# Cross-attention scores from folded query and key weights, and one bank for both router products

## The diff under test

With q = Wq x + bq and k = Wk c + bk, a score is x' Wq' Wk c + (bq' Wk) c + x' Wq' bk + bq' bk. The change computes the product of the two weights once, in round 0 (`fold`), puts it where the query weights were, and takes the context itself in place of the keys. The term bq' Wk becomes the bias of the query (`neg_w`). The last two terms are constant along a row of the scores: they are taken from one-column products of the normed input with Wq' bk (`row_constants`, eight products of one column in bank `rq`), get the last term added on VectorE, and enter the bias of the exponential in a second small operation on VectorE. The two router products of a round, 64 columns each, go to one bank, with one reduction and one negation on VectorE for both. The names in the ring of sums change with this: `kx0`, `kx1` and one `route` go, `rq` comes after `qx1`.

```diff
@@ -95,11 +95,13 @@
     s1, s2, s3, s4 = (n in stages for n in (1, 2, 3, 4))
     last = s3 and not s1 and not s2
     turns = [["rT0", "rT1"] * s4, ["xnT0", "xnT1"] * s1, ["keyT"] * s4, [], [], [], [], ["pT0", "pT1"] * s3, [], ["qT3"] * s1]
-    sums = [["gvar", "kx0", "kx1", "vx0"] * s3, ["route0", "route1"] * s4 + ["wo0", "wo1"] * s3, ["qa0", "qb0"] * s1,
-            ["kv0"] * s1 + ["qx0", "qx1"] * s3, ["qa1"] * s1 + ["x0", "x1"] * s3, ["qb1"] * s1 + ["x2", "x3"] * s3,
+    sums = [["gvar", "vx0"] * s3, ["route"] * s4 + ["wo0", "wo1"] * s3, ["qa0", "qb0"] * s1,
+            ["kv0"] * s1 + ["qx0", "qx1", "rq"] * s3, ["qa1"] * s1 + ["x0", "x1"] * s3, ["qb1"] * s1 + ["x2", "x3"] * s3,
             ["kv1"] * s1, ["vx1"] * s3, ["h0"] * s3, ["gmean"] * s2 + ["h1"] * s3]
+    if stages == (1, 2):
+        sums[0] = ["small", "fold"]
     if last:
-        sums[0], sums[1] = ["gvar", "kx0", "kx1"], ["wo0", "wo1", "vx0", "route0", "route1"]
+        sums[0], sums[1] = ["gvar"], ["wo0", "wo1", "vx0", "route"]
     for s in range(UNITS + 2):
         if s2 and 1 <= s <= UNITS:
             turns[s] += [f"dT{s - 1}{h}" for h in range(2)]
...
@@ -494,28 +499,33 @@
                 ps, freed = filled(act, ring, name)
                 nc.scalar.copy(dst, ps.rearrange("p (a b) -> p a b", a=dst.shape[1])).then_inc(freed, 1)
-            def context_key(n):
-                ps, freed = filled(act, sums, f"kx{n}")
-                nc.scalar.activation(kx[:, n, :], ps, ACT.Identity, bias=col[:, KB + n:KB + n + 1]).then_inc(freed, 1)
+            def fold():
+
+                ps, freed = filled(act, sums, "fold")
+                nc.scalar.copy(wx_sb[:, 0, :, :], ps.rearrange("p (a b) -> p a b", a=TT)).then_inc(freed, 1)
             def query(n):
+                if rd.first(3) and n == 0:
+                    act.wait_ge(folded, 3)
                 ps, freed = filled(act, sums, f"qx{n}")
-                nc.scalar.activation(qx[:, n, :], ps, ACT.Identity, bias=neg_qb[:, n:n + 1], scale=-1.0).then_inc(freed, 1)
+                nc.scalar.activation(qx[:, n, :], ps, ACT.Identity, bias=neg_w[:, n:n + 1], scale=-1.0).then_inc(freed, 1)
             def context_weights(q):
                 if rd.first(3) and q == 0:
                     act.wait_ge(spare_done, 16)
                 act.wait_ge(xmax, (r - 1) * 4 + (q + 1))
                 bank, _ = sums[f"x{q}"]
-                nc.scalar.activation(pr[:, q, :], psum[:, bank, :], ACT.Exp, bias=lowx[:, q:q + 1], scale=-1.0,
+                nc.scalar.activation(pr[:, q, :], psum[:, bank, :], ACT.Exp, bias=biasx[:, q:q + 1], scale=-1.0,
                                      accum_out=denx[:, q:q + 1]).then_inc(free[bank], 1)
-            def route(t):
-                act.wait_ge(rmax_in, (r - 2) * TT + (t + 1))
-                bank, _ = sums[f"route{t}"]
-                nc.scalar.activation(pexp[:, t, :], psum[:, bank, 0:EXPERTS], ACT.Exp, bias=rnm[:, t:t + 1],
-                                     scale=1.0, accum_out=rden1[:, t:t + 1]).then_inc(free[bank], 1)
+            def route():
+                act.wait_ge(rmax_in, r - 1)
+                bank, _ = sums["route"]
+                for t in range(TT):
+                    ins = nc.scalar.activation(pexp[:, t, :], psum[:, bank, t * EXPERTS:(t + 1) * EXPERTS], ACT.Exp,
+                                               bias=rnm[:, t:t + 1], scale=1.0, accum_out=rden1[:, t:t + 1])
+                ins.then_inc(free[bank], 1)
             def unit(s, between=None):
...
@@ -529,8 +539,8 @@
                     turned(s - 1)
             def gap0():
-                if s3:
-                    context_key(0)
+                if rd.key == 0:
+                    fold()
             def gap2():
                 if s4:
@@ -550,16 +560,13 @@
             if "a" in part:
                 unit(0, gap0)
-                if s3:
-                    context_key(1)
                 if s4:
                     halves(turns, "rT0", rT[:, 0:2, :])
                     halves(turns, "rT1", rT[:, 2:4, :])
                 if s3:
                     halves(sums, "vx0", vx[:, 0:2, :])
                 if s4:
-                    route(0)
-                    route(1)
+                    route()
                 if s1:
                     halves(turns, "xnT0", xnT[:, 0:2, :])
                 unit(1)
...
@@ -752,8 +759,7 @@
             def choose():
-                emptied(dve, sums, "route0")
-                emptied(dve, sums, "route1")
+                emptied(dve, sums, "route")
                 after(4, vec.reciprocal(rr[:, :], rden1[:, :]))
                 vec.tensor_scalar(prob[:, 0, :], pexp[:, 0, :], rr[:, 0:1], None, ALU.mult)
                 after(4, vec.tensor_scalar(prob[:, 1, :], pexp[:, 1, :], rr[:, 1:2], None, ALU.mult))
@@ -783,7 +789,9 @@
                 if s3:
                     for q in queries:
                         ps, _ = filled(dve, sums, f"x{q}")
-                        vec.tensor_reduce(lowx[:, q:q + 1], ps, AX.X, ALU.min).then_inc(xmax, 1)
+                        after(3, vec.tensor_reduce(lowx[:, q:q + 1], ps, AX.X, ALU.min))
+                        vec.tensor_scalar(biasx[:, q:q + 1], lowx[:, q:q + 1], rowx[:, q:q + 1], rowx[:, q:q + 1],
+                                          ALU.subtract, ALU.add).then_inc(xmax, 1)
             def mixed(t):
                 if s3:
@@ -805,6 +813,14 @@
             def first_half():
+                if rd.key == 0:
+                    ps, freed = filled(dve, sums, "small")
+                    vec.tensor_copy(u[:, :], ps[:, 0:TT]).then_inc(folded, 1)
+                    vec.tensor_copy(both[:, :], ps[:, 2 * TT:2 * TT + 1]).then_inc(folded, 1)
+                    vec.tensor_scalar(neg_w[:, :], ps[:, TT:2 * TT], -1.0, None, ALU.mult).then_inc(folded, 1)
+                    dve.wait_ge(folded, 3)
+                    alone(dve)
+                    dve.sem_inc(freed, 1)
                 if s2:
                     lowest(0, 1)
                 if s3:
@@ -837,10 +853,9 @@
                     for t in range(TT):
                         normalise(1, t, x1[:, t, :], xn2[:, t, :], r - 1)
                 if s4:
-                    for t in range(TT):
-                        ps, _ = filled(dve, sums, f"route{t}")
-                        after(4, vec.tensor_reduce(rmx[:, t:t + 1], ps[:, 0:EXPERTS], AX.X, ALU.max))
-                        vec.tensor_scalar(rnm[:, t:t + 1], rmx[:, t:t + 1], -1.0, None, ALU.mult).then_inc(rmax_in, 1)
+                    ps, _ = filled(dve, sums, "route")
+                    after(4, vec.tensor_reduce(rmx[:, :], ps[:, 0:TT * EXPERTS].rearrange("p (t e) -> p t e", t=TT), AX.X, ALU.max))
+                    vec.tensor_scalar(rnm[:, :], rmx[:, :], -1.0, None, ALU.mult).then_inc(rmax_in, 1)
                 if s1:
                     halves(turns, "xnT1", xnT[:, 2:4, :])
                 if s2:
...
@@ -877,6 +892,9 @@
             if s1:
                 rope(2)
             sort(*early)
+            if s3:
+                ps, freed = filled(dve, sums, "rq")
+                vec.tensor_scalar(rowx[:, :], ps[:, 0:4], both[:, 0:1], None, ALU.add).then_inc(freed, 1)
             unit(4)
             if s1:
                 rope(3)
...
@@ -1019,13 +1037,24 @@
             def turn_queries(n):
                 turn(f"qT{n}", [qk[:, t, j * P:(j + 1) * P] for j in (2 * n, 2 * n + 1) for t in range(TT)])
-            def context_k(n):
-                product(f"kx{n}", [[(wx_sb[:, 1, t, n * P:(n + 1) * P], ct[:, t, :]) for t in range(TT)]])
+            def fold_weights():
+
+                pe.wait_ge(later_in, 16 * 3)
+                half = [slice(a * P, (a + 1) * P) for a in range(TT)]
+                qw, kw, kb = wx_sb[:, 0, :, :], wx_sb[:, 1, :, :], col[:, KB:KB + TT]
+                qb = col[:, QB:QB + TT]
+                product("small", [[(qw[:, j, s], kb[:, j:j + 1]) for j in range(TT)] for s in half]
+                        + [[(kw[:, j, s], qb[:, j:j + 1]) for j in range(TT)] for s in half]
+                        + [[(qb_wide[:, j, :], kb[:, j:j + 1]) for j in range(TT)]], 1)
+                product("fold", [[(qw[:, j, s], kw[:, j, :]) for j in range(TT)] for s in half], T)
+
+            def row_constants():
+                product("rq", [[(xn2[:, t, q * P:(q + 1) * P], u[:, t:t + 1]) for t in range(TT)] for q in range(4)], 1)
             def context_scores(q):
                 ps, done = begin(pe, sums, f"x{q}")
-                mm(ps, qx[:, 0, q * P:(q + 1) * P], kx[:, 0, :], True, False)
-                mm(ps, qx[:, 1, q * P:(q + 1) * P], kx[:, 1, :], False, True).then_inc(done, 1)
+                mm(ps, qx[:, 0, q * P:(q + 1) * P], ct[:, 0, :], True, False)
+                mm(ps, qx[:, 1, q * P:(q + 1) * P], ct[:, 1, :], False, True).then_inc(done, 1)
             heads = tab[:, HEADS:HEADS + P]
@@ -1053,10 +1082,12 @@
                 product("gvar", [[(heads, gdev[:, :])]], UNITS)
                 if rd.first(3):
```

(30 more changed lines are left out.)

## What the kernel has to compute

```python
# cross-attention: X1, X2 are (N, 256, 512): here the 256 tokens are the feature axis, the 512 values the positions
q = jnp.einsum('ndl,ed->nle', X1, QW) + Qb
k = jnp.einsum('ndl,ed->nle', X2, KW) + Kb
v = jnp.einsum('ndl,ed->nle', X2, VW) + Vb
scores = jnp.einsum('nqd,nkd->nqk', q, k)
attn = jax.nn.softmax(scores, axis=-1)
H = jnp.einsum('nqk,nkd->nqd', attn, v)
return jnp.swapaxes(H, -1, -2)
...
# router
logits = x @ router_w.T
probs = jax.nn.softmax(logits, axis=-1)
wts, idx = jax.lax.top_k(probs, K)          # K = 8 of E = 64
...
x = x + attention(_layernorm(x))
x = x + cross_attention(_layernorm(x), ctx_2048)
x = x + experts(_layernorm(x))
```

## The kernel as it stood

| | before |
|---|---|
| median of 3 runs | 1828.99 us (1827.99 to 1829.15) |
| profiled execution, its own time | 1830.6 us |
| its span in the profile | 1828.8 us |
| mean granted TensorE clock | 0.97 |
| TensorE busy | 1704.4 us (93%) |
| TensorE weight loads | 886.2 us (48%) |
| VectorE busy | 1320.4 us (72%) |
| ScalarE busy | 830.2 us (45%) |
| GpSimd busy | 705.8 us (39%) |

### One profiled run, no edit

How to read it: one execution, slowest core, us unless ns; L and a number is a source line. 1 busy time by engine, 2 the same in 40 slices (tenths; PEclk the granted TensorE clock), 3 DMA queues, 4 the chain that set the end, 5 groups by cost and what they waited for, 6 DMA issues and landing times. The chain is left out here.

```text
span 1828.8 us, 30943 instructions
## 1 busy us (share of the span) xinstructions
PE 1704.4 (93%) x9410; PEld 886.2 (48%) x9410; DVE 1320.4 (72%) x3721; ACT 830.2 (45%) x2962; POOL 705.8 (39%) x903
## 2 busy tenths in 40 slices
PE   6689999999999999999999999999999988489996
PEld 2354555555555555555555555555555444233332
DVE  2566787878787878787878878787878674565553
ACT  0454645454545454545464646454546451122321
POOL 2344444444443434343434444444434331024342
PEclk9889999999999999999999999999999989689999
DMA  5000101000010101010101010100000405299996
GB/s 203 24 1 12 35 26 36 24 28 31 23 36 23 36 14 45 11 47 11 47 11 47 11 47 11 47 11 36 11 36 12 192 13 230 90 345 373 372 370 201
DMA packets 45220, 145.48 MB, mean 80 GB/s; under 512 B 3632, under 2 KB 3888, under 8 KB 44912
## 3 DMA queue, kind: packets, MB, share of 16 engines
q1 hardware_dynamic: 38000, 127.02, 18.1%
q0 software_dynamic: 7168, 17.83, 4.1%
HBM read 118.08 MB, written 26.76 MB: 79 GB/s over the span
## 5 line engine op out<-in xcount | busy, mean ns | idle before, releaser
L419 POOL TENSOR_SCALAR ex<-ex,rden 128x128 f32<-128x128 f32 (+1 forms) x512 | 403.8, 804 | 528.9 <-DVE cmul L694 528.9
L477 ACT ACTIVATE ex<-psum,low 128x128 f32<-128x128 f32 (+1 forms) x1024 | 417.1, 422 | 398.3 <-DVE low L685 398.2
L939 PE MATMUL psum<-wqkv_sb,xnT 128*128 128x512 f32 x768 | 356.4, 608 | 7.0 <-DVE rope L676 6.2
L685 DVE TENSOR_REDUCE low<-psum 128x2 f32<-128x256 f32 (+1 forms) x512 | 259.5, 549 | 58.2 <-PE psum L972 58.2
L939 PE MATMUL psum<-wo_sb,oT 128*128 128x512 f32 x512 | 226.7, 596 | 3.8 <-DVE oT L830 3.4
L703 DVE SCALAR_TENSOR_TENSOR diff<-ex,cmul 128x128 f32<-128x128 f32 (+1 forms) x512 | 190.8, 434 | 42.7 <-POOL ex L419 42.6
L939 PEld LDWEIGHTS psum<-wqkv_sb,xnT 128*128 128x128 f32 x768 | 140.6, 193 | 161.9 <-issue 161.8
L477 ACT ACTIVATION_READ_ACCUMULATOR ex<-psum,low 128x1 f32 x1024 | 211.7, 207 | 0.0
L398 POOL TENSOR_SCALAR ve<-mv 128x1 f32<-128x1 f32 x96 | 22.0, 229 | 377.4 <-DVE mv L650 377.2
L485 ACT COPY diffT<-psum 128x384 f32<-128x384 f32 x256 | 111.3, 495 | 90.1 <-PE psum L949 88.5
L939 PEld LDWEIGHTS psum<-wo_sb,oT 128*128 128x128 f32 x512 | 95.5, 191 | 113.4 <-issue 109.2
(11 more groups left out here) (170 smaller groups left out, 2412.9 us busy)
## 6 DMA issues: line engine op xcount, KB each, us to landing
w_slot<-wexp SPq DMA_DIRECT2D x32, 1536.0 KB, 16.8
w_slot<-wexp SPq DMA_DIRECT2D x32, 768.0 KB, 18.7
table<-row SPq DMA_DIRECT2D x16, 576.0 KB, 2.8
xt<-x SPq DMA_DIRECT2D x16, 512.0 KB, 3.2
ct<-ctx SPq DMA_DIRECT2D x16, 512.0 KB, 3.2
x<-x SPq DMA_DIRECT2D x16, 512.0 KB, 3.2
out<-x SPq DMA_DIRECT2D x16, 512.0 KB, 2.7
wqkv_sb<-wqkv SPq DMA_DIRECT2D x3, 1024.0 KB, 8.2
```

The costliest lines, as they stand in the source:

```text
L419: ins = nc.gpsimd.tensor_scalar(ex[:, j % 2, 2 * h, s], ex[:, j % 2, 2 * h, s], rden[:, j % 2, k:k + 1], None, ALU.mult)
L477: ins = nc.scalar.activation(ex[:, j % 2, q, s], psum[:, q, s], ACT.Exp, bias=low[:, j % 2, k:k + 1], scale=-1.0, accum_out=den[:, j % 2, ...
L685: ins = vec.tensor_reduce(low[:, j % 2, at:at + 2], psum[:, 2 * h:2 * h + 2, t * P:P + 2 * t * P], AX.X, ALU.min)
L939: return nc.tensor.matmul(out_, lhsT, rhs, start=start, stop=stop)
```

## Measured

The kernel now needs 4.8% more time.

| | before | after |
|---|---|---|
| median time | 1829.07 us | 1916.97 us (1913.89 to 1918.30) |
| ratio, 95% interval | | 1.048 [1.047, 1.049] |
| span of the profiled execution | 1828.8 us | 1915.4 us |
| mean granted TensorE clock | 0.970 | 0.935 |
| TensorE busy | 1704.4 us | 1741.3 us |

The change costs 88 us, four times what was forecast. The first view is the windows of the kernel after, all engines; it answers to the earlier trace rows.

The account below looks back on a forecast made before the run. The prediction took TensorE, at a granted clock of 1.00, as the limit. It summed 1.8 + 0.3 - 0.7 = 1.4 us per full round, 18 us in 13, plus some 3 and about 1, to about 22: 1850 us, range 1836 to 1861.

Parts of the forecast that it names:

- TensorE is the limit: Loop of rounds, 400 to 1400 us: TensorE busy 989 of 1000 us at clock 1.00, so its work and new waits count.
- the new wait: Before the turning of the router rows: without the keys TensorE arrives at about 685.2 and waits until about 687.9.
- only about 0.7 come back: Start of a round: removing the keys' eight matmuls, 3.68 us, saves about 0.7 us, as the turning awaits VectorE's rows.
- The one-column products and their bank, 1.8 + 0.3 us: Per round: 16 matmuls paced by weight loads cost 1.8 us; waiting for the first query product's bank costs 0.3 us.
- off TensorE's path: VectorE's wait for row constants, its second small operation per score bank and two saved evictions don't count for TensorE.
- The sum of work and waits, 22 us: Whole kernel: 18 us in 13 full rounds, some 3 us for the fold, about 1 us in short end rounds.
- 1.4 had been reckoned: Each full round: 1.8 + 0.3 - 0.7 = 1.4 us slower; 13 such rounds give 18 us.
- 4 had been reckoned: Outside the full rounds: the fold some 3 us once in a filling round, the short end rounds about 1 us.

## Afterwards

### Why the prediction was wrong

The direction was right and the size was not: 1850 us was forecast, with 1861 as the upper bound, and 1917 was measured.

**The main cause.** TensorE's granted clock fell to half twice in twelve of the thirteen full rounds and once in the other, where it had stayed at 1.00 in all of them before. The change made both places: by taking out the matmuls of the context keys it left TensorE idle for 2.75 us at the start of a round, where it waits for VectorE to normalise the router rows, and it put 16 matmuls of one column, the constants of the score rows, behind the query products. With matmuls that nobody reads put into that wait, and 64 columns in place of one in the row constants, no work or dependence removed, the kernel took 1858.6 us: 58 of the 88 us are the clock. With only the wait filled it took 1874.2 us, with only the columns widened 1882.4 us.

**The step that failed** is the first: "TensorE is the limit ... at a granted clock of 1.00 ... so what counts is TensorE's work and any new wait of it". The clock of before was taken for a property of the kernel, and a fall of it was put at nothing. The clock had held while TensorE was busy for 989 of 1000 us, and the same prediction was about to break that dense order. It priced the new wait at its length, 2.7 us, while the matmuls behind it took 2.7 us more than at full clock (1.97 for 1.04, 3.62 for 1.89). It priced the one-column products at 1.8 us, while the two groups of matmuls behind them took 1.6 us more (1.55 for 0.87, 4.57 for 3.70). The Trainium skill, on its page "TensorE: Matmul & The Clock Gate", section "HAM oscillation — how this bites in real kernels", tells of another kernel in which a wait for DMA of about 3 to 5 us in each pass of a loop lowers the clock, so that every tile starts at the low one. Here a wait of 2.75 us, on VectorE, was enough in every full round of the change, and the clock fell also behind a stretch in which TensorE's only pause was 0.32 us.

**Removal of the keys, "only about 0.7 come back".** Right in mechanism and size. The turning of the router rows began 4.2 us after VectorE had begun the chain that leads to these rows (617.63 to 621.86), in place of 4.9 (683.74 to 688.60), so of the 3.68 us of matmuls 0.6 came back before the clock took it. The fold alone, without the row constants, took 1840.9 us, 0.7% slower than before; with the wait filled by unread matmuls it took 1828.8 us, the time of before, though a round was 0.3 us shorter. So even at full clock the fold won no time that could be measured: the keys had stood in a gap that VectorE's chain left anyway. Moving the context values into the gap gave little (1908.8 us): behind the router rows a second chain, through ScalarE's exponentials, opened a wait of 1.60 us.

**The one-column products and their bank, 1.8 + 0.3 us.** They measured 1.95 + 0.32 us. Pricing them by their weight loads was right: the 16 loads alone took 1.86 us, and 64 columns took 2.00 us where one column took 1.95.

**VectorE's and ScalarE's other changes "off TensorE's path".** Right. These are the lists of the waits of TensorE in the kernel after and, below the dots, in the kernel before, 400 to 1400 us (engine and line that waited, what for: us in total, times, longest). They show no new waits but the two above:

```profile
PE psum L967 <- DVE row L662: 27.5, 10, 2.7
PE psum L957 <- DVE gmv L934: 5.9, 10, 0.6
PE psum L957 <- ACT qx L512: 3.2, 10, 0.3
PE psum L967 <- ACT diffT L490: 2.7, 11, 0.2
...
PE psum L939 <- DVE gmv L916: 5.5, 11, 0.5
PE psum L949 <- ACT diffT L485: 2.4, 10, 0.2
PE psum L949 <- DVE diff L703: 1.6, 10, 0.2
```

**The sum of work and waits, 22 us.** With both falls of the clock taken away 30 us remained: about 1.75 us in each of 13 rounds (94.6 against 92.9) where 1.4 had been reckoned, 23 us, and 5 to 7 us outside them (the spans, 1856.7 and 1828.8 us, differ by 28), where 4 had been reckoned. This part was a little short, and 1858.6 us would have lain inside the stated range; the clock is what carried the time out of it.

**What stays open** is what decides whether the clock falls, and for how long. In these runs no full round has a fall without one of the two causes, but neither cause brings one every time. With the row constants left out, the same wait of 2.74 us brought no fall in three of thirteen rounds. With the wait filled, the one-column products brought none in four of thirteen; with the context values moved ahead of the router rows they brought one in only two. This is also where the sizes don't add up. The row constants and the common bank together cost 76 us (1917.0 less the fold alone's 1840.9). Their own 2.3 us and the slow matmuls behind them, 1.6 us, give 51 to 55 us in 13 or 14 rounds. Most of the rest lies in the fall at the start of a round, which is longer and comes more often with them: its low stretch lasted 6.8 us in twelve full rounds and 3.4 in one, while without them it lasted 3.4 us in nine and 6.8 in one and was absent in three. The traces show this but don't explain it.

### What to carry to other kernels

A TensorE that is busy to 99% at full clock is a state to be kept: before matmuls are taken out of such a loop, ask what then fills their place, and if the answer is a wait of some microseconds in every pass, price the half clock behind it beside the wait itself: here 2.75 us of waiting brought another 2.7 us in the matmuls behind it. Taking work out of a gap that another engine's chain sets saves next to nothing, and it may cost. Look at the clock over all passes and not in one, as one pass may show a fall and the next, with the same wait, none.

A group of matmuls with a single column costs its weight loads, and the clock can fall behind it although the engine shows as busy; where such products can't be avoided, look at the granted clock behind them, and try more columns.

### What the runs showed of the hardware

- The granted clock fell with TensorE busy, but for a pause of 0.32 us, behind 16 fp32 matmuls of one column that took 1.95 us: it was at 0.50 about 1.2 us after their end. This came in 12 of 13 full rounds of the change, in 9 with the wait filled and in 2 with the context values moved ahead. With 64 columns, 2.00 us, after the same wait, it stayed at 1.00 in all 13.
- The same wait of 2.74 to 2.75 us in every round brought a fall in 13 of 13 full rounds of the change and in 10 of 13 without the row constants.
- Unread matmuls of 2.8 us per round, put into that wait, made the kernel 43 us faster (1917.0 to 1874.2 us).
- Two shorter waits, 0.92 and 1.60 us with 1.1 us of work between them, lowered the clock as one of 2.75 us did, in 11 of 13 full rounds, and for no shorter a time: 0.50 from about 826 to about 836 us in the round that was read.
- A matmul of 128 rows and one column, fp32, came every 0.12 us (1.95 us for 16), as did one of 64 columns (2.00 us for 16): the 16 weight loads, 1.86 us in both cases, set the pace of both.
